# Second attention layer: queries projected 512 columns at a time instead of 256

### What does this kernel compute?

```python
# x: (8, 512, 32, 32), so 8 batches, 512 channels, n = 1024 positions
h = _group_norm(x, gn_scale, gn_bias)         # layer 1, one head of 512 channels
q = _conv1x1(h, wq, bq)
k = _conv1x1(h, wk, bk)
v = _conv1x1(h, wv, bv)
attn = jnp.einsum('bci,bcj->bij', q, k) * c ** (-0.5)
attn = jax.nn.softmax(attn, axis=2)
out = jnp.einsum('bcj,bij->bci', v, attn)
return x + _conv1x1(out, wp, bp)
```

### What does the change do?

`q1_hi` and `q1_lo` hold 512 queries instead of 256. Queries are projected twice a batch: those of units 2 and 3 after the scores of unit 1, and those of units 0 and 1 of the next batch between the transposes of unit 3. One projection fills two ring slots, two output tiles of 512 columns in each; it was one slot, four output tiles of 256 columns. After the scores of units 0 and 2 no projection follows.

```diff
+        NEXT_Q_AT = 1
         def order(last):
             items = [("V", 0), ("V", 1)]
             for s in range(U):
                 items += [("S", s, 0), ("S", s, 1)]
-                if s + 1 < U:
-                    items.append(("Q", s + 1))
+                if s == NEXT_Q_AT:
+                    items += [("Q", 1, 0), ("Q", 1, 1)]
                 if s == 0:
                     items += [("V", 2), ("V", 3)]
                 if not last and s in (MEANS_AT, VARS_AT):
                     items.append(("GN", s))
-            return items if last else items + [("Q", U)]
-        pre = [("Q", U)]
+            return items if last else items + [("Q", 2, 0), ("Q", 2, 1)]
+        pre = [("Q", 2, 0), ("Q", 2, 1)]
...
-            def project_q(u, at, par, ms=range(KT)):
-                cols = slice((u % U) * QU, (u % U + 1) * QU)
-                for m in ms:
-                    for kt in range(KT):
-                        rows = slice(m * P, (m + 1) * P)
-                        mm = three(nc, slot[:, at, m * QU:(m + 1) * QU], w_g[kt][:, 0, rows], w_g[kt][:, 1, rows],
-                                   n_his[par][:, kt, cols], n_los[par][:, kt, cols], kt == 0, kt == KT - 1)
+            def project_q(half, m, at, par):
+                cols = slice(half % 2 * HALF, (half % 2 + 1) * HALF)
+                rows = slice(m * P, (m + 1) * P)
+                for kt in range(KT):
+                    mm = three(nc, slot[:, at, m % 2 * HALF:(m % 2 + 1) * HALF], w_g[kt][:, 0, rows], w_g[kt][:, 1, rows],
+                               n_his[par][:, kt, cols], n_los[par][:, kt, cols], kt == 0, kt == KT - 1)
                 return mm
...
-                    if s + 1 < U:
-                        r.wait_free(pe, act_released, dve_released, b, ("Q", s + 1))
-                        project_q(s + 1, r.slot(("Q", s + 1)), par).then_inc(slot_full, 1)
+                    if s == NEXT_Q_AT:
+                        for m in range(KT):
+                            piece = ("Q", 1, m // 2)
+                            if m % 2 == 0:
+                                r.wait_free(pe, act_released, dve_released, b, piece)
+                            mm = project_q(1, m, r.slot(piece), par)
+                            if m % 2 == 1:
+                                mm.then_inc(slot_full, 1)
...
                 for a in range(TURNS):
                     turn_item(U - 1, a)
                     if not last:
-                        mm = project_q(U, r.slot(("Q", U)), 1 - par, [a])
-                        if a == KT - 1:
+                        piece = ("Q", 2, a // 2)
+                        if a % 2 == 0:
+                            r.wait_free(pe, act_released, dve_released, b, piece)
+                        mm = project_q(2, a, r.slot(piece), 1 - par)
+                        if a % 2 == 1:
                             mm.then_inc(slot_full, 1)
```

More of the change, by code:

```diff
@@ L1241, in attend_single @@
         n_los = (n_lo, sb("n1_lo", [P, KT, N], F32R))
-        q_hi = sb("q1_hi", [P, KT, QU], F32R)
-        q_lo = sb("q1_lo", [P, KT, QU], F32R)
+        pt_hi = sb("pt1_hi", [P, JT, QU], F32R)
         x_in = sb("x1_in", [P, 2, N])
@@ L1248, in attend_single @@
         v_lo = sb("v1_lo", [P, JT, C], F32R)
+        q_hi = sb("q1_hi", [P, KT, HALF], F32R)
+        q_lo = sb("q1_lo", [P, KT, HALF], F32R)
         probs = sb("probs1", [P, PROBS, N])
-        pt_hi = sb("pt1_hi", [P, JT, QU], F32R)
         pt_lo = sb("pt1_lo", [P, JT, QU], F32R)
@@ L1368, in _ @@
             pe.wait_ge(g_loaded, 32)
-            project_q(U, 0, 0).then_inc(slot_full, 1)
+            for m in range(KT):
+                mm = project_q(2, m, m // 2, 0)
+                if m % 2 == 1:
+                    mm.then_inc(slot_full, 1)
             for kt in range(KT):
@@ L1406, in scores @@
                         pe.wait_ge(dve_released, r.dve_before(b))
[L1407 to L1410, removed]
+                    elif t == 0 and half == 0 and u == NEXT_Q_AT + 1:
+                        pe.wait_ge(act_released, r.act_done(b, ("Q", 1, 1)))
+                        pe.wait_ge(dve_released, r.dve_done(b, ("Q", 1, 1)))
+                    qs = slice((u % 2 * TILES + t) * P, (u % 2 * TILES + t + 1) * P)
                     cols = slice(half * HALF, (half + 1) * HALF)
@@ L1467, in body @@
                 if not last:
-                    r.wait_free(pe, act_released, dve_released, b, ("Q", U))
                     pe.wait_ge(norm.lo_done, b * KT + (B * KT + 2 * KT))
@@ L1481, in _, with q_his @@
         def _(act):
-            def q_his(at):
-                for m in range(KT):
-                    done = nc.scalar.activation(q_hi[:, m], slot[:, at, m * QU:(m + 1) * QU], ACT.Identity,
+            def q_his(piece, at):
+                for m in (2 * piece, 2 * piece + 1):
+                    done = nc.scalar.activation(q_hi[:, m], slot[:, at, m % 2 * HALF:(m % 2 + 1) * HALF], ACT.Identity,
                                                 bias=turned[:, T_KBQ, m:m + 1])
                 done.then_inc(act_released, 1)
-            act.wait_ge(slot_full, 1)
-            q_his(0)
+            for piece in range(2):
+                act.wait_ge(slot_full, piece + 1)
+                q_his(piece, piece)
             def body(b, par, last):
@@ L1530, in body @@
                     exponentials(s, 1)
-                    if s + 1 < U:
-                        act.wait_ge(slot_full, r.full(b, ("Q", s + 1)))
-                        q_his(r.slot(("Q", s + 1)))
+                    if s == NEXT_Q_AT:
+                        for piece in range(2):
+                            act.wait_ge(slot_full, r.full(b, ("Q", 1, piece)))
+                            q_his(piece, r.slot(("Q", 1, piece)))
                     if s == 0:
@@ L1542, in body @@
                 if not last:
-                    act.wait_ge(slot_full, r.full(b, ("Q", U)))
-                    q_his(r.slot(("Q", U)))
+                    for piece in range(2):
+                        act.wait_ge(slot_full, r.full(b, ("Q", 2, piece)))
+                        q_his(piece, r.slot(("Q", 2, piece)))
             over_pairs(act, body)
@@ L1549, in _, with q_los @@
         def _(dve):
-            def q_los(at):
-                for m in range(KT):
+            def q_los(piece, at):
+                for m in (2 * piece, 2 * piece + 1):
                     done = nc.vector.scalar_tensor_tensor(
-                        q_lo[:, m], slot[:, at, m * QU:(m + 1) * QU], turned[:, T_KBQ, m:m + 1], f(q_hi[:, m]),
+                        q_lo[:, m], slot[:, at, m % 2 * HALF:(m % 2 + 1) * HALF], turned[:, T_KBQ, m:m + 1], f(q_hi[:, m]),
                         ALU.add, ALU.subtract)
@@ L1571, in _ @@
                 dot_part(0, 0, i)
-            dve.wait_ge(act_released, 1)
-            q_los(0)
+            for piece in range(2):
+                dve.wait_ge(act_released, piece + 1)
+                q_los(piece, piece)
             def body(b, par, last):
@@ L1652, in body @@
                     inverses(s, 1)
-                    if s + 1 < U:
-                        dve.wait_ge(act_released, r.act_done(b, ("Q", s + 1)))
-                        q_los(r.slot(("Q", s + 1)))
+                    if s == NEXT_Q_AT:
+                        for piece in range(2):
+                            dve.wait_ge(act_released, r.act_done(b, ("Q", 1, piece)))
+                            q_los(piece, r.slot(("Q", 1, piece)))
                     if s == 0:
@@ L1674, in body @@
                 if not last:
-                    dve.wait_ge(act_released, r.act_done(b, ("Q", U)))
-                    q_los(r.slot(("Q", U)))
+                    for piece in range(2):
+                        dve.wait_ge(act_released, r.act_done(b, ("Q", 2, piece)))
+                        q_los(piece, r.slot(("Q", 2, piece)))
                     dve.wait_ge(norm.lo_done, b * KT + (B * KT + 2 * KT))
```

### What does the profiler show before the change?

How to read it: one execution, slowest core, us unless ns; L and a number is a source line. 1 busy time by engine, 2 the same in 40 slices (tenths; PEclk the granted TensorE clock), 3 DMA queues, 4 the chain that set the end, 5 groups by cost and what they waited for, 6 DMA issues and landing times. The chain is left out here.

```text
span 3434.5 us, 59026 instructions
## 1 busy us (share of the span) xinstructions
PE 3369.2 (98%) x22656; PEld 3045.6 (89%) x22656; DVE 2064.8 (60%) x3485; ACT 1832.9 (53%) x3537; POOL 1096.3 (32%) x1044
## 2 busy tenths in 40 slices
PE   8999999999999999999999999999999999999999
PEld 5998898898898898899889889889998999989998
DVE  3786687587488488578668758743443434434333
ACT  2786588488488488578658848822222222222221
POOL 2345245245245244434524524512020220202200
PEclk9999999999999999999999999999999999999999
DMA  9333432533532533524343253331121211112101
GB/s 346 92 106 100 130 97 76 158 87 87 160 87 77 151 97 83 156 79 108 101 126 100 76 159 83 93 111 51 61 74 38 74 50 62 57 55 74 50 25 38
DMA packets 203191, 329.08 MB, mean 96 GB/s; under 512 B 23584, under 2 KB 154784, under 8 KB 200864
## 3 DMA queue, kind: packets, MB, share of 16 engines
q1 hardware_dynamic: 202912, 325.30, 31.8%
HBM read 178.41 MB, written 46.14 MB: 65 GB/s over the span
## 5 line engine op out<-in xcount | busy, mean ns | idle before, releaser
L1178 POOL TENSOR_SCALAR probs<-probs,inverse 128x1024 f32<-128x1024 f32 x512 | 575.5, 1125 | 1140.8 <-DVE inverse L1093 1140.8
L1097 DVE TENSOR_TENSOR pt_lo<-turn,pt_hi 128x512 fp32r<-128x512 f32 x1024 | 700.5, 685 | 72.6 <-ACT pt_hi L992 51.9
L984 ACT ACTIVATE probs<-slot,neg_max 128x1024 f32<-128x1024 f32 x512 | 569.6, 1113 | 206.5 <-DVE neg_max L1087 206.5
L992 ACT ACTIVATE pt_hi<-turn 128x512 fp32r<-128x512 f32 x1024 | 610.0, 596 | 127.7 <-PE turn L854 112.3
L854 PE MATMUL turn<-tables,probs 128*128 128x128 f32 x4096 | 619.4, 274 | 35.4 <-POOL probs L1178 19.3
L1087 DVE TENSOR_REDUCE neg_max<-slot 128x1 f32<-128x1024 f32 x512 | 619.1, 1211 | 1.2
L854 PEld LDWEIGHTS turn<-tables,probs 128*128 128x128 f32 x4096 | 485.3, 141 | 122.4 <-POOL probs L1178 28.2
L870 PE MATMUL mix<-pt_hi,vt 128*128 128x256 f32 x2048 | 494.1, 323 | 3.8 <-DVE pt_lo L1097 2.8
L870 PE MATMUL mix<-pt_lo,vt 128*128 128x256 f32 x2048 | 410.4, 281 | 0.0
L1690 POOL TENSOR_SCALAR probs<-probs,inverse 128x1024 f32<-128x1024 f32 x64 | 71.6, 1119 | 922.5 <-DVE inverse L1609 922.5
L870 PEld LDWEIGHTS mix<-pt_hi,vt 128*128 128x128 f32 x2048 | 309.3, 191 | 7.1 <-DVE pt_lo L1097 4.4
(11 more groups left out here) (160 smaller groups left out, 6765.5 us busy)
## 6 DMA issues: line engine op xcount, KB each, us to landing
q_both<-stage SPq DMA_DIRECT2D x496, 128.0 KB, 2.4
x_in<-x SPq DMA_DIRECT2D x88, 512.0 KB, 4.4
w_b<-w_split_dram SPq DMA_DIRECT2D x64, 512.0 KB, 4.2
w_a<-w_split_dram SPq DMA_DIRECT2D x64, 512.0 KB, 4.7
k_both<-stage SPq DMA_DIRECT2D x256, 64.0 KB, 2.0
x_in<-x SPq DMA_DIRECT2D x64, 256.0 KB, 4.0
probs<-x SPq DMA_DIRECT2D x32, 512.0 KB, 5.1
x<-probs SPq DMA_DIRECT2D x32, 512.0 KB, 5.5
```

The lines of the kernel that those rows point to most:

```text
L984: nc.scalar.activation(probs[:, k, :], slot[:, r.slot(("S", i, e)), :], ACT.Exp, bias=neg_max[:, k:k + 1], accum_out=total[:, k:k + 1]).th ...
L992: nc.scalar.activation(pt_hi[:, a], turn[:, a % 2], ACT.Copy).then_inc(turn_hi, 1)
L1097: nc.vector.tensor_tensor(pt_lo[:, a], turn[:, a % 2], f(pt_hi[:, a]), ALU.subtract).then_inc(turn_lo, 1)
L1178: nc.gpsimd.tensor_scalar(probs[:, k, :], probs[:, k, :], inverse[:, k:k + 1], 1.0, ALU.mult, ALU.mult).then_inc(probs_ready, 1)
```

### How fast was the old version?

| | |
|---|---|
| median of three runs | 3438.24 us |
| profiled execution, its own time | 3436.35 us |
| its span | 3434.5 us |
| PE busy | 3369.2 us, 98% |
| PEld busy | 3045.6 us, 89% |
| DVE busy | 2064.8 us, 60% |
| ACT busy | 1832.9 us, 53% |
| POOL busy | 1096.3 us, 32% |
| granted TensorE clock, mean | 0.997 of full speed |

### What was predicted before the run?

The prediction took TensorE, busy 98% of the span, to bound the kernel. From 3438.24 us it took off 8.5 for wide matmuls and added 4.9 for a new wait, giving 3434.6 us, range 3430.0 to 3437.8.

### Did it help?

The kernel needs nearly the same time, 0.16% less.

| | before | after |
|---|---|---|
| median of 16 runs | 3438.91 us | 3433.44 us |
| lowest to highest | 3436.84 to 3441.61 us | 3430.25 to 3435.53 us |
| span of the profiled execution | 3434.5 us | 3432.5 us |
| matmuls | 22656 | 21888 |

The ratio is 0.9984, with a 95% interval of 0.9976 to 0.9991. The changed kernel is 5.5 us faster, or 0.16%; the interval leaves out 1.

What follows compares the result with a forecast made beforehand.

Steps and rivals of the forecast that it cites:

- a change within 0.2%: Whole kernel: time within 0.2% of before, chance 0.73; faster by over 0.2% had 0.22, slower 0.05.
- The wide matmuls save a fixed cost each: Layer 1 query projections: one wide matmul replaces two narrow, saving 0.0124 us; 768 make 9.5 us, taken as 8.5.
- the cut: Layer 1 projections: gain lowered from 9.5 to 8.5 us, expecting wide matmuls slightly slower where other engines are busy.
- TensorE waits for the first residual sum behind unit 2's scores: Mixes after unit 2's scores, third output tile: TensorE stands still about 0.7 us in seven batches, 4.9 us in all.
- No wait at the second slot of the PSUM ring: Projection after unit 1's scores: second slot free about 3 us after them, under 5.4 us of matmuls, no wait.

### Why was the prediction right, and where its sizes were off?

Forecast were 3434.6 us, 3.6 us less than before, and a change within 0.2%. Measured were 3433.44 us, 5.5 us under the kernel before (ratio 0.9984, interval 0.9976 to 0.9991). The time came out closer than the gain: the forecast started from 3438.24 us, and the kernel before measured 3438.91 beside the changed one. The main cause: 768 matmuls fewer, each with its weight load, save 8.7 us of fixed cost on an engine that is busy 98% of the time, and a wait of 0.79 us in each of seven batches, new with the change, gives 5.5 us back.

A batch is worked in four units of 256 queries, 0 to 3; the mixes of a unit multiply its probabilities with the values. The terms are read from the distance from batch to batch, between VectorE's copies of the key biases, which come once a batch. It repeats within 0.07 us in a trace. The times of whole runs are coarser, and agree only within their intervals. TensorE's stretches of one later batch, in us, from the start of the first matmul to the start of the next work:

| | before | after | new order, matmuls split back to 256 |
|---|---|---|---|
| all projections of queries | 23.45 | 22.27 | 23.32 |
| unit 1's mixes, behind unit 2's scores | 11.60 | 12.39 | 12.38 |
| unit 3's mixes | 11.62 | 11.51 | 11.52 |
| whole batch | 144.53 | 143.98 | 145.06 |

**The wide matmuls save a fixed cost each.** This was forecast as 0.0124 us each, 9.5 us in all, cut to 8.5 because the other engines are busy. With the new order kept and the matmuls alone split back to 256 columns, a batch lasted 145.06 us instead of 143.98. That is 1.08 us, 8.7 us over eight batches. The mechanism was right and the size close. The reason given for the cut was not tested, and the cut was partly luck: behind unit 1's scores the split cost 0.62 us for 48 wide matmuls (10.89 to 11.51), 13 ns each, about the forecast without a cut. Between the transposes of unit 3, where each piece of projection follows a group of transposes, it cost only 0.43 us for the other 48 (11.38 to 11.81), 9 ns each. The whole run with the matmuls split back took 3439.27 us, 5.8 us more than the changed kernel, which is less than 8.7; the intervals of the two are each over 5 us wide. A matmul dropped is also a weight load dropped, and no run separates the two.

The start-to-start time is 119.8 ns for 256 columns and 226.7 for 512. The other 256 columns add 106.9 ns, which leaves about 13 ns that do not grow with the columns. The Trainium skill, "TensorE: Matmul & The Clock Gate", section "Back-to-back issue gap", gives the gap of an isolated matmul of N columns at 2.4 GHz as N / 2.4 + 2.5 ns, and about 131 ns a matmul for a stream of weight loads and matmuls at 512 columns. By the constant of 2.5 ns this change would save an estimated 768 x 2.5 ns = 1.9 us. In this trace, a stream in which each matmul has its own weight load, the constant is 13 ns and a matmul of 512 columns takes 226.7 ns; it disagrees with both figures, and the measurement decides.

**TensorE waits for the first residual sum behind unit 2's scores.** This was forecast as 0.7 us a batch, 4.9 us in all: without the projection as cover, the mixes start 5.75 us earlier, while the sum stands in VectorE's list behind the next norm's coefficients, which wait for GpSimd's power (the reciprocal square root of that norm), which stands behind a scaling of the probabilities that did not move. The trace shows this chain step by step. With the sum alone moved ahead of the coefficients, a batch fell from 143.98 to 143.19 us and the kernel took 3426.59 us, 6.9 us less than the changed one. The wait is thus 0.79 us a batch, 5.5 us over seven. The same move of the sum in the kernel before changed nothing (144.54 against 144.53 us), so the wait came with the change. With the power moved ahead of the scaling instead, a batch of the changed kernel took 143.55 us, so the scaling is a part of the cause. The term was too small by 0.09 us a batch: after the step of 0.81 us, where 0.12 is usual, the next step took 0.22 instead of 0.12, and only the first had been counted.

**No wait at the second slot of the PSUM ring.** It was forecast that the exponential of unit 1's last scores would be done under the first half of the projection. The 48 wide matmuls take 10.88 us, 0.2267 us each from start to start, as in a stream without a wait.

**Missed: a wait that the change took away.** The prediction looked for new waits only. In the kernel before, the mixes of unit 3 began with their weights waiting 0.2 us for the last low parts of the transposes, seven times, 1.3 us in all. The longer pieces of projection between those transposes now cover that, and those waits are gone after the change. With narrow matmuls in the new order, a batch is 0.53 us longer than before although it holds the whole new wait of 0.79 us. So 0.26 us a batch come back, 1.8 us over seven. The steps of TensorE around that wait were 0.26 and 0.22 us where 0.12 is usual, which makes 0.24 us of it. This was read from the traces and not tried by itself.

For a batch the terms are -1.08 - 0.26 + 0.79 = -0.55 us (144.53 to 143.98). This sum closes by its making, as the 0.26 is what is left over; the steps around the removed wait are what bears it out. Over the layer the terms make -8.7 - 1.8 + 5.5 = -5.0 us, against 5.5 less measured; the missed term is most of the difference to the 3.6 us that were forecast. The traces themselves have layer 1 only 3.6 us shorter (1160.39 to 1156.77 us from the first projection matmul to the start of the last sum), because the one after has a stretch at half clock in its last batch, which the one before has not.

That stretch lies behind the last transposes, where TensorE stood idle for 0.98 us between two groups of eight transposes and for 1.42 us between the second group and the mixes. Windows of the kernel after, with busy times and counts of PE, PEld, DVE, ACT and POOL, then the granted clock, the DMA share and GB/s:
```profile
3413.00:3415.00 2.00, 0.84 (x7) 0.43 (x5) 1.22 (x3) 1.19 (x2) 0.00 (x0) 1.00 0.38 127
3415.00:3419.00 4.00, 3.74 (x19) 3.75 (x20) 0.20 (x1) 0.00 (x0) 0.00 (x0) 0.59 0.00 0
3419.00:3423.00 4.00, 4.00 (x35) 4.00 (x34) 0.68 (x2) 0.00 (x0) 0.00 (x0) 0.98 0.00 0
```
In four microseconds 19 matmuls ran where the kernel before, in the like stretch at clock 1.00, ran 31. Most of the stretch was at 1.2 instead of 2.4 GHz. From the first of these last transposes to the start of the last sum the kernel took 17.98 us instead of 16.49, so 1.5 us went here; without that layer 1 would be 5.1 us shorter, near the sum of the terms. All six traces of this study have the same idle times there, within 0.01 us. Only this one and the one with the power moved ahead of the scaling show the dip, so it is no sure effect of the change; why it came in these two is open.

### What carries over to other kernels?

Where TensorE is busy 98% of the time, as here, halving the number of matmuls for the same columns pays the fixed cost of each, 11 ns a matmul dropped, and little more. Before an item is taken out of a fixed order, ask what it covered, on every engine: here a projection of 5.75 us hid a chain over GpSimd and VectorE, and moving one short sum ahead of that chain was worth 5.5 us, as much again as the change itself. Look at both signs too, since a longer piece elsewhere may hide a wait that was open.

### What did the hardware show that was not expected?

With GpSimd's power put ahead of its scaling of the probabilities, a VectorE instruction on 128x4 elements took 0.89 us instead of 0.16. It began 0.24 us after a GpSimd scaling of 1.12 us and ended with it, within 0.01 us, and so in all seven batches; both read SBUF, the small one with two inputs there. A batch came out at 143.55 us, 0.36 over the 143.19 that moving the sum had reached.

The kernel before has such a hold too, once in each of seven batches. VectorE's small sum of the raw maxima and the key biases took 1.50 us instead of 0.16 beside GpSimd's low part of the norm, and ended 0.01 us after it. Timeline of VectorE and GpSimd, kernel before:
```profile
2969.38 2.40 POOL L477 TENSOR_TENSOR n_lo<-x_in,n_hi 128x1024 fp32r<-128x1024 f32 x1
2970.29 1.50 DVE L1600 TENSOR_TENSOR neg_full<-neg_raw,key_bias 128x1 f32<-128x1 f32 x1
```

The Trainium skill, "SBUF — State Buffer", section "SBUF: two separate sides", says that VectorE and GpSimd share one pair of ports under an exclusive lock, which a VectorE instruction with two SBUF inputs contends for with a GpSimd instruction that reads SBUF, and that the loser blocks for the whole instruction. These rows agree: the short one waited for the long one's end. One row does not fit as it stands: the coefficient just ahead, with two SBUF inputs as well, began 0.04 us after the scaling by the record (2945.40 against 2945.36) and took its usual 0.16 us. Starts on GpSimd are rough in the record, so this is open.
